# Residual products of the first batch moved behind z, and a new order of the work in every batch

**Profiler page.** The page is one execution under the profiler, slowest core; times in us unless marked ns, Lnnn a source line. Parts: engine busy times, 40 slices in busy tenths (PEclk is TensorE's granted clock), DMA queues, the critical chain, the costliest instruction groups (busy, mean ns, idle before and its releaser), DMA issues.

```text
span 518.5 us, 5660 instructions
## 1 busy us (share of the span) xinstructions
PE 441.4 (85%) x1728; PEld 193.9 (37%) x1728; DVE 463.9 (89%) x426; ACT 428.3 (83%) x819; POOL 421.4 (81%) x201
## 2 busy tenths in 40 slices
PE   7978878979999699978999699978999699658785
PEld 6433222422363135422363135422363135312563
DVE  6789699989998999989998999989898999999953
ACT  3589896799979997999979997999979996797532
POOL 8679899889888887889888897889888887998500
PEclk9999797997999799997999799998999899877998
DMA  8061608300660027500660026500670026400000
GB/s 241 11 121 43 162 8 221 96 1 1 162 160 24 1 48 172 126 0 1 161 166 21 1 48 166 131 0 1 163 162 22 0 47 166 113 14 6 1 21 21
DMA packets 27390, 39.29 MB, mean 76 GB/s; under 512 B 3832, under 2 KB 10072, under 8 KB 27360
## 3 DMA queue, kind: packets, MB, share of 16 engines
q1 hardware_dynamic: 25168, 38.38, 30.5%
q10 hardware_dynamic: 2192, 0.55, 0.5%
HBM read 3.27 MB, written 2.10 MB: 10 GB/s over the span
## 4 chain that ended last, share of the span: by engine, by line
ACT 31%; DVE 28%; PE 24%; issue 13%; DMA 2%; SPq 1%; POOL 1%; POOLq 0%; DVEq 0%; ACTq 0%
DVE state L1442 17%; ACT decay_ps L817 11%; DVE state L1452 6%; PE dense_ps L571 4%; PE dense_ps L578 3%; PE y_ps L489 2%; ACT L817 2%; PE dense_ps L518 2%; ACT squares L907 2%; DVE g L1460 2%; ACT L846 1%; ACT z_abs L854 1%; ACT x L823 1%; PE dense_ps L516 1%; PE y_ps L487 1%
## 5 line engine op out<-in xcount | busy, mean ns | idle before, releaser
L1442 DVE TENSOR_TENSOR_SCAN state<-decay_ps,prod 128x512 f32<-128x512 f32 x256 | 297.3, 1207 | 26.8 <-ACT decay_ps L817 19.9
L1216 POOL TENSOR_TENSOR prod<-du_rep,b_rep 128x2048 f32<-128x2048 f32 x62 | 281.5, 4542 | 17.8 <-DVE state L1442 16.6
L817 ACT ACTIVATE decay_ps<-delta_rep,a_neg 128x512 f32<-128x512 f32 x252 | 165.5, 687 | 18.6 <-DVE state L1442 16.9
L1452 DVE TENSOR_TENSOR state<-state,c_ps 128x1536 f32<-128x1536 f32 (+1 forms) x63 | 117.8, 1869 | 1.7 <-PE c_ps L473 0.4
L489 PE MATMUL y_ps<-state,gather 128*32 128x512 f32 x504 | 78.8, 701 | 8.5 <-POOL state L1247 6.6
L1247 POOL TENSOR_TENSOR state<-state,c_rep 128x512 f32<-128x512 f32 x48 | 61.3, 1277 | 0.5
L516 PE MATMUL dense_ps<-h_t,tap_t 128*128 128x512 f32 x128 | 58.4, 598 | 1.1 <-ACT h_t L891 1.1
L473 PE MATMUL c_ps<-bc,pick 64*128 64x512 f32 x64 | 33.4, 522 | 29.8 <-DVE state L1452 29.8
L473 PEld LDWEIGHTS c_ps<-bc,pick 64*128 64x128 f32 x64 | 12.5, 196 | 71.2 <-DVE state L1452 48.9
L516 PEld LDWEIGHTS dense_ps<-h_t,tap_t 128*128 128x128 f32 x128 | 23.2, 189 | 30.1 <-issue 30.1
L817 ACT ACT_TABLE_LOAD x24 | 30.8, 1283 | 0.4
(11 more groups left out here) (212 smaller groups left out, 691.7 us busy)
## 6 DMA issues: line engine op xcount, KB each, us to landing
du_rep<-z_wm SPq DMA_DIRECT2D x64, 256.0 KB, 4.5
delta_rep<-z_ln SPq DMA_DIRECT2D x64, 256.0 KB, 4.6
out_dram<-y_out SPq DMA_DIRECT2D x7, 256.0 KB, 2.2
state<-L_attn_in_proj_w_in ACTq DMA_DIRECT2D x1, 256.0 KB, 3.3
x_all<-L_attn_x_in SPq DMA_DIRECT2D x1, 256.0 KB, 3.8
state<-L_ffn_w_gate_in SPq DMA_DIRECT2D x1, 192.0 KB, 9.3
state<-L_ffn_w_up_in SPq DMA_DIRECT2D x1, 192.0 KB, 3.5
state<-L_ffn_w_down_in SPq DMA_DIRECT2D x1, 192.0 KB, 4.5
```

Source lines behind the costliest of these rows:

```text
L817: A(decay_ps[n % DECAYS][:, :], decay_ps[n % DECAYS][:, :] if spread_first else delta_rep[:, h, c, :], ACT.Exp, scale=a_neg[:, col:col + 1 ...
L1216: TT(prod[quad % 2][:, :, :], du_rep[:, h, :, :], b, ALU.mult).then_inc(prod_ready, 1)
L1442: dve.tensor_tensor_scan(state[n // BLOCKS % 2][:, n % BLOCKS, :], decay_ps[n % DECAYS][:, :], prod[n // BLOCKS % 2][:, n % BLOCKS, :], 0. ...
L1452: TT(state[quad % 2][:, mine, :], state[quad % 2][:, mine, :], c_ps[:, :].unsqueeze(1).broadcast_to([P, BLOCKS - mine.start, T]), ALU.mult ...
```

**Starting point.**

- time, median of 3 runs: 519.96 us (519.75 to 520.17)
- the profiled execution's own time: 520.37 us
- its span: 518.5 us
- VectorE busy: 463.9 us (89%)
- TensorE busy: 441.4 us (85%)
- ScalarE busy: 428.3 us (83%)
- GpSimd busy: 421.4 us (81%)
- granted TensorE clock, mean: 0.934 of full speed
- chain that ended last: ACT 31%, DVE 28%, PE 24%, issue 13%, DMA 2%

**Reference program.**

```python
h = x * rsqrt(mean(x * x, -1) + 1e-5) * norm_w
xs, res = split(h @ in_proj_w.T, 2)
u = silu(causal_conv(xs, conv_w) + conv_b)              # 4 taps
delta, Bm, Cm = split(u @ x_proj_w.T, [64, 80])
delta = softplus(delta @ dt_proj_w.T + dt_b)             # "z" before the softplus
A = -exp(A_log)
# over the 512 steps, for each of 256 x 16 states:
state = exp(delta * A) * state + delta * u * Bm
y = sum_n(state * Cm) + u * D
a = (y * silu(res)) @ out_proj_w.T + x
x1 = layernorm(x + a)
f = (silu(x1 @ gate.T) * (x1 @ up.T)) @ down.T           # int weights / 127
out = layernorm(x1 + f)
```

**Patch.** The residual products of batch 0 leave the list of head jobs. They run behind z, before b0, into a decay bank and the bank of C; ScalarE copies them raw to SBUF, and one Silu over both halves is done later, in the first batch. The xb product waits for each half of u by itself. The turning of the A_log weights is parted from that of the output weights. The mean squares of batches 6 and 7 move from the head into the first batch. The banks of the dense jobs and the order of the instructions on TensorE, ScalarE, GpSimd and VectorE are new in the first, the middle and the last batches. The diff is cut: of the first batch only the new orders of ScalarE and VectorE are shown, and GpSimd's order and the last batch are left out.

```diff
-    "first": ("h xs0 xs1 res0 res1 xd z0 z1 gate0 gate1 gate2 b0 b1 d0 b2 d1 b3").split(),
-    "mid": ("h proj xs0 res0 xs1 res1 xd z0 z1 x1 gate0 gate1 d0 gate2 up0 up1 d1 b0 b1 up2 b2 b3 down").split(),
+    "first": ("h xs0 res0 xs1 res1 xd z0 z1 gate0 b0 gate1 gate2 b1 d0 d1 b2 b3").split(),
+    "mid": ("h proj xs0 res0 xs1 res1 xd z0 z1 x1 gate0 gate1 d0 gate2 up0 up1 d1 b0 up2 b1 b2 b3 down").split(),
...
-BANK = {"h": 0, "xs0": 1, "proj": 0, "xs1": 2, "res0": 0, "res1": 1, "xd": 2, "z0": 0, "z1": 2,
-"x1": 0, "gate0": 1, "up0": 1, "gate1": 0, "up1": 0, "gate2": 2, "up2": 0, "b0": 1, "b1": 0,
+BANK = {"h": 0, "xs0": 1, "proj": 2, "xs1": 0, "res0": 2, "res1": 1, "xd": 0, "z0": 2, "z1": 0,
+"x1": 1, "gate0": 1, "up0": 1, "gate1": 0, "up1": 0, "gate2": 2, "up2": 2, "b0": 1, "b1": 0,
...
-HEAD_JOBS = ["h", "xs0", "res0", "xs1", "res1", "xd", "z0", "z1", "b0", "du0", "du1", "b1", "b2", "b3"]
+HEAD_JOBS = ["h", "xs0", "xs1", "xd", "z0", "z1", "b0", "du0", "du1", "b1", "b2", "b3"]
...
     def late_weights():
-        pe.wait_ge(ld_out, 32)
-        pe.wait_ge(al_sorted, 1)
-        e = HALVES * BLOCKS
-        for q in range(CHUNKS):
-            turn(y_ps[:, q * e:(q + 1) * e], al_q[:, q, :], ident[0:e, 0:e])
+        pe.wait_ge(a_exped, 1)
         for h in range(HALVES):
             last = turn(y_ps[:, (1 + h) * P:(2 + h) * P], out_raw[:, h * P:(h + 1) * P], ident[:, :])
         last.then_inc(wt_turned, 1)
...
+    def first_res():
+        pe.wait_ge(wt_taken, 3)
+        for h, ps in enumerate((decay_ps[2], c_ps)):
+            mm(ps[:, :], res_t[:, h, :], h_t[:, TAPS - 1:], start=True, stop=True).then_inc(res_full, 1)
...
+    def decay_weights():
+        pe.wait_ge(ld_out, 32)
+        pe.wait_ge(al_sorted, 1)
+        e = HALVES * BLOCKS
+        for q in range(CHUNKS):
+            last = turn(y_ps[:, q * e:(q + 1) * e], al_q[:, q, :], ident[0:e, 0:e])
+        last.then_inc(wt_turned, 1)
...
     def spread_delta(n):
         if n >= DECAYS:
             pe.wait_ge(scanned, n - DECAYS + 1)
+        if n == 2:
+            pe.wait_ge(res_held, 1)
         mm(decay_ps[n % DECAYS][:, :], spread[:, n, :], delta[:, 0, :], start=True, stop=True
            ).then_inc(delta_spread, 1)
...
     def spread_c(it, quad):
+        if it.k0 == 0 and quad == 0:
+            pe.wait_ge(res_held, 2)
...
         elif kind == "xd":
-            it.wait_taken(pe, "xs0")
-            it.wait_taken(pe, "xs1")
             for h in range(HALVES):
+                it.wait_taken(pe, f"xs{h}")
                 last = mm(ps[:, :], xb_t[:, h, :], u[it.next][:, h, :],
                           start=(h == 0), stop=(h == HALVES - 1))
...
         # TensorE
     def steady_batch(it):
-        stir(it, "h", 2)
+        stir(it, "h", 3)
         job(it, "h")
         sum_states(it, QUADS - 1, -1)
         spread_c(it, 0)
         job(it, "proj")
         job(it, "xs0")
-        spread_c(it, 1)
         job(it, "res0")
         sum_states(it, 0)
+        spread_c(it, 1)
         job(it, "xs1")
         job(it, "res1")
-        spread_c(it, 2)
         job(it, "xd")
         sum_states(it, 1)
+        spread_c(it, 2)
         job(it, "z0")
         job(it, "z1")
         spread_c(it, 3)
         sum_states(it, 2)
         job(it, "x1")
         sum_states(it, 3)
+        spread_c(it, 4)
         job(it, "gate0")
-        spread_c(it, 4)
         job(it, "gate1")
         job(it, "d0")
+        sum_states(it, 4)
         spread_c(it, 5)
-        sum_states(it, 4)
         job(it, "gate2")
         job(it, "up0")
         job(it, "up1")
         job(it, "d1")
+        sum_states(it, 5)
         job(it, "b0")
+        job(it, "up2")
+        spread_c(it, 6)
         job(it, "b1")
-        sum_states(it, 5)
-        job(it, "up2")
         job(it, "b2")
-        spread_c(it, 6)
         job(it, "b3")
         job(it, "down")
         spread_c(it, 7)
         sum_states(it, 6)
...
                 # TensorE, head
                     pe.wait_ge(wt_taken, 2)
-                if name == "res0":
-                    pe.wait_ge(wt_taken, 3)
                 if name == "xd":
...
                 if name == "z0":
+                    decay_weights()
+                if name == "b0":
                     late_weights()
-                if name == "b0":
+                    first_res()
                     pe.wait_ge(consts, 1)
...
         # ScalarE
     def steady_batch(it):
         scale_x(it)
-        exp_decays(it, 0, 1)
-        take_h(it)
-        exp_decays(it, 1, 4)
+        exp_decays(it, 0, 3)
         hold_c(it, 0)
+        take_h(it, "h")
+        exp_decays(it, 3, 4)
         scale_y(it)
+        exp_decays(it, 4, 6)
         take_proj(it)
-        exp_decays(it, 4, 8)
+        exp_decays(it, 6, 7)
         means(it)
+        exp_decays(it, 7, 8)
+        squares1(it)
+        exp_decays(it, 8, 10)
         hold_c(it, 1)
-        squares1(it)
-        exp_decays(it, 8, 11)
+        exp_decays(it, 10, 11)
         silu(it, "xs", u, 0)
         silu(it, "res", sres, 0)
         silu(it, "xs", u, 1)
         silu(it, "res", sres, 1)
-        exp_decays(it, 11, 13)
+        exp_decays(it, 11, 14)
         take_xd(it)
-        exp_decays(it, 13, 16)
+        exp_decays(it, 14, 15)
         hold_c(it, 2)
+        exp_decays(it, 15, 17)
         z_parts(it, 0)
+        normalise(it)
+        exp_decays(it, 17, 18)
         z_parts(it, 1)
-        normalise(it)
-        exp_decays(it, 16, 17)
         z_exp(it)
-        exp_decays(it, 17, 19)
+        exp_decays(it, 18, 19)
         z_sum(it)
         take_x1(it)
-        exp_decays(it, 19, 21)
+        exp_decays(it, 19, 22)
         z_error(it)
-        exp_decays(it, 21, 22)
+        exp_decays(it, 22, 23)
         z_log(it)
-        exp_decays(it, 22, 24)
+        exp_decays(it, 23, 24)
         take_delta(it, 0)
         take_gate(it, 0)
         take_gate(it, 1)
         take_gate(it, 2)
         exp_decays(it, 24, 28)
         take_delta(it, 1)
+        exp_decays(it, 28, 29)
         take_b(it, 0)
         take_b(it, 1)
-        exp_decays(it, 28, 30)
+        exp_decays(it, 29, 31)
         take_b(it, 2)
-        exp_decays(it, 30, 31)
         take_b(it, 3)
         exp_decays(it, 31, 32)
         take_down(it)
         squares2(it)
...
     def head(it):
-        for name, dst, h in (("xs", u, 0), ("res", sres, 0), ("xs", u, 1), ("res", sres, 1)):
-            silu(it, name, dst, h)
+        silu(it, "xs", u, 0)
+        silu(it, "xs", u, 1)
...
+        act.wait_ge(wt_turned, 5)
+        A(a_exp[:, :], y_ps[:, 0:CHUNKS * HALVES * BLOCKS], ACT.Exp).then_inc(a_exped, 1)
...
-        act.wait_ge(wt_turned, 5)
-        A(a_exp[:, :], y_ps[:, 0:CHUNKS * HALVES * BLOCKS], ACT.Exp).then_inc(a_exped, 1)
...
+        hold_res(0)
...
+    def hold_res(h):
+        act.wait_ge(res_full, h + 1)
+        A(sres[0][:, h, :], (decay_ps[2], c_ps)[h][:, :], ACT.Copy).then_inc(res_held, 1)
...
+    def silu_res():
+        act.wait_ge(res_held, 2)
+        A(sres[0][:, :, :], sres[0][:, :, :], ACT.Silu).then_inc(res_ready, 1)
...
         # ScalarE, the new order of the first batch
+    def first_batch(it):
+        scale_x(it)
+        second_half(Iteration(-1))
+        exp_decays(it, 0, 2)
+        hold_res(1)
+        exp_decays(it, 2, 3)
+        take_b(Iteration(-1), 1)
+        late_copy()
+        take_b(Iteration(-1), 2)
+        exp_decays(it, 3, 4)
+        hold_c(it, 0)
+        take_h(it, "h")
+        exp_decays(it, 4, 6)
+        take_b(Iteration(-1), 3)
+        second_log()
+        exp_decays(it, 6, 11)
+        hold_c(it, 1)
+        exp_decays(it, 11, 12)
+        silu(it, "xs", u, 0)
+        silu(it, "res", sres, 0)
+        silu(it, "xs", u, 1)
+        hold_c(it, 2)
+        silu(it, "res", sres, 1)
+        silu_res()
+        take_xd(it)
+        exp_decays(it, 12, 14)
+        z_parts(it, 0)
+        exp_decays(it, 14, 16)
+        z_parts(it, 1)
+        z_exp(it)
+        exp_decays(it, 16, 17)
+        z_sum(it)
+        exp_decays(it, 17, 18)
+        take_weights(it, 0)
+        exp_decays(it, 18, 20)
+        take_weights(it, 1)
+        exp_decays(it, 20, 21)
+        take_b(it, 0)
+        exp_decays(it, 21, 23)
+        z_error(it)
+        take_weights(it, 2)
+        z_log(it)
+        exp_decays(it, 23, 24)
+        take_delta(it, 0)
+        exp_decays(it, 24, 27)
+        take_delta(it, 1)
+        exp_decays(it, 27, 29)
+        take_b(it, 1)
+        take_b(it, 2)
+        exp_decays(it, 29, 30)
+        take_b(it, 3)
+        exp_decays(it, 30, 32)
...
         # GpSimd
+    def late_root():
+        pool.wait_ge(ms_ready, 5)
+        TT(x_rs[:, (B - 2) * TILES:], x_ms[:, (B - 2) * TILES:], powm[:, (B - 2) * TILES:], ALU.pow
+           ).then_inc(rs_ready, 1)
...
         # VectorE
     def mean_square(n, lo, hi):
-        TT(x_sq[:, lo * M:hi * M], flat, flat, ALU.mult).then_inc(ms_step, 1)
```

(202 more changed lines are left out.)

51 lines of the change are left out of this document (6 added, 45 removed).

**Estimate beforehand.** The prediction took TensorE's chain of waits to bound the head and VectorE's work to leave little to win in steady batches. Head, first batch and middle batches summed as 519.96 - 1.7 + 0.7 - 1.8 = 517.2 us, range 512.5 to 521.5.

**After the run.** The edit cost 2.5% of the run time.

The changed kernel takes 532.41 us (median of 4 runs, 531.48 to 534.79) against 519.94 us: slower by a ratio of 1.0247, 95% interval 1.0209 to 1.0284, 12.5 us. The profiled execution took 531.51 us, its span is 529.5 us.

A forecast was written before the change was run, and what follows sets the result against it.

The forecast's parts named there:

- The late squares: First batch: two extra squares and row sums on VectorE, 4.1 us at most; with ScalarE's extra work, 0.7 us lost.
- 5.68 us of idle time: VectorE's idle time from 36 to 91 us, 55.00 - 49.32, much of it before the scans get going.
- the 1.35 us that the forecast took for a square: First batch, VectorE: each extra square takes 1.35 us at the most, with 0.70 us for its row sum.
- The middle batches: Six middle batches: the new order wins 0.3 us in each, 1.8 us, out of 3.97 us of VectorE idle per batch.
- the three decays in a row: Start of each middle batch: three decays ahead of the copy of h serve the scans, but delay h for the next convolution.
- strongest way to slower: Middle batches: VectorE waits for ScalarE once more each, 0.7 us, six times, 4.2 us, giving 523.2 us; no separate chance given.
- The head: Head, TensorE's chain: two residual products of 0.86 us each move behind z, into the wait for the softplus, winning 1.7 us.
- 1.7 us leaves the chain: Head: moving the residual products shortens the serial chain up to delta_rep's landing, counted as 1.7 us off the kernel's time.
- The worry about ScalarE's copies and the wide Silu: First batch: ScalarE gets two raw copies and a double-width Silu instead of two Silus, within the 0.7 us lost.
- The last batch: Last batch: VectorE is busy 56.60 of 57.00 us, so nothing is expected of its new order.

**Why the prediction was wrong.**

It forecast 517.2 us, a gain of 2.8, and the kernel took 532.4, outside the range and on the other side. Two causes of about the same size make nearly all of the 12.5 us: two mean squares that now run on VectorE beside GpSimd's products (undone alone, 5.2 us less) and a swap of two GpSimd lines in the middle batches (undone alone, 6.0 us less). The forecast saw neither.

**The late squares (forecast: with ScalarE's extra work 0.7 us lost; measured: 5.2 us).** The mean squares of batches 6 and 7 were counted as at most 4.1 us of VectorE work, to fall mostly into its 5.68 us of idle time. With them put back into the head the kernel took 527.2 us (525.2 to 529.2), 5.2 less; put alone into the kernel before, they cost 6.8. The amount of work was not the miss: unstretched it is 3.1 us, the scaling that the forecast left out included. Two steps behind it failed.

The first is the duration. A VectorE product of two SBUF operands, and a scaling of an SBUF operand, stood until GpSimd's running product ended, and GpSimd is in a product of 4.5 us for 36 of the 58.8 us of a middle batch. A square of 0.67 us took 3.65, the scaling of 4 numbers 3.65 instead of 0.17. In all VectorE spent 9.9 us on the two groups in the changed kernel, 6.8 of them stretch. The same amount of work with one operand in PSUM took 0.66, 0.69 and 0.16 us nearby, with GpSimd at work beside it. The trace of the kernel before had the effect already: the operation on z_e took 1.23 us beside a product and 0.42 where none ran, and the 1.35 us that the forecast took for a square began at 4.73 us beside a GpSimd operation that ran to 5.68.

The Trainium skill states the rule in "SBUF — State Buffer", Who interferes with whom: VectorE and GpSimd share a port pair that one of them holds for a whole instruction, and VectorE needs it for two SBUF inputs, when GpSimd reads SBUF too, or in a mode with two ports, which a tensor_scalar may enter, while a row sum never does. Beside GpSimd's products the traces agree in all three points (3.65 us for the square, 3.65 and 3.08 for the two tensor_scalar operations, 0.69 for the row sum). By that rule alone each stretched operation could cost up to a product's 4.5 us, an estimate, and the prediction should have given it as a rival. That the pair is held for the whole instruction, whatever GpSimd does, the traces don't bear out: a GpSimd power of 24 numbers a partition ran from 24.96 to 29.12 us in the kernel before, and VectorE products of two SBUF operands within it took 0.69 us each.

The second is the overlap. The forecast put much of the idle time before the scans get going, which the windows don't show: 4.33 of the 5.68 us is one wait for GpSimd's product ahead of scan 12, and the scans start at 32.31 us, before the window. So even work that isn't stretched was not hidden: the operations with the PSUM operand, 3.1 us, made the first batch 2.7 us longer. How the 5.2 us divide between the two steps isn't settled. By the first batch the late squares made it 68.4 us and the unstretched work 66.8, where it is 64.0 without either; by times it is 5.2 us against 1.4.

**The middle batches (forecast: 0.3 us won in each of six; measured: 3.2 us lost over the six).** The forecast weighed ScalarE's order and left out GpSimd's, where, among other changes that the diff leaves out, two lines were swapped: the product for the next batch now comes before the weighing for quad 6 of this one. The product waits for a transfer and takes 4.5 us, TensorE works in order and stood 1.7 us for the weighing in batch 2, and what queued behind it made VectorE wait 2.75 us for y (4.9 us over batches 2 to 5). With the swap alone undone the changed kernel took 526.4 us, 6.0 less, and batches 1 to 6 took 347.0 us together instead of 353.0 (349.9 before). So the rest of the new middle orders does win, 2.9 us over six batches against the forecast 1.8. Whether it wins by the three decays in a row, as the forecast had it, was not tried. The forecast did name a new wait in every middle batch as its strongest way to slower, 523.2 us, but looked for it at ScalarE, where the waits for decays in batches 2 to 5 went down, from 13.1 to 11.6 us; with the middle and last orders alone the kernel took 524.3.

**The start of the first batch (not in the forecast).** Scan 4 was put ahead of the first weighing, and VectorE stood 2.75 us for the product it needs. The operation on z_e, now behind it, fell into GpSimd's next product and took 3.08 us. GpSimd's product of quad 3 was put behind a weighing that waits for ScalarE's copy of C. With the squares, the swap and these three undone together the kernel took 520.8 us (518.0 to 521.7), so 11.6 of the 12.5 us lie in them. Undoing the squares and the swap one at a time gave 5.2 and 6.0 us, which leaves little for the start by times. By the traces it is more: the first batch went from 68.4 us to 64.0 with the squares in the head, and to 61.1 with the start undone too. Two traces of the same first batch differ by 1.3 us, so the share of the start isn't settled better than that.

**The head (forecast: 1.7 us; measured: about 0.8).** The chain was read rightly: without the residual products TensorE began z at 21.37 us instead of 23.00. Of those 1.63 us the first scan kept 1.36 (30.95 instead of 32.31). With the head's part alone the kernel took 519.7 us against 520.5 beside it, 0.8 us, which the interval can't tell from nothing. The step that failed is "1.7 us leaves the chain" as a gain in the end time. The worry about ScalarE's copies and the wide Silu was needless, as the first batch then took 58.9 us, not longer than before (59.6).

**The last batch** was forecast as without effect. From the first scan of batch 7 to the end it took 77.1 us instead of 76.7, so that held.

**What to carry to other kernels.**

Before work is moved to an engine with idle time, look up where in the timeline that time lies: 4.33 of 5.68 us were one wait, and 3.1 us of work put elsewhere cost 2.7. Then ask for each operation what it shares with its neighbour: beside a GpSimd that streams from SBUF, the VectorE products with a PSUM operand and the row sums of these kernels took their own time, and a square or a scaling with all its inputs in SBUF stood for as long as the neighbour's product still ran, however small it was. A swap of two lines on an engine off the critical path can cost much (6.0 us here), when an engine that works in order waits for the second line; check every such pair for a wait on a transfer in the line that now comes first. And undo the parts of a large reordering one by one: here the middle order with one swap undone was 0.5% faster than the kernel before, inside a change that was 2.5% slower.

**What the runs showed of the hardware.**

VectorE's busy time contains waiting: 59.05 us in a first batch, against 49.32 before, where the added work was 3.1 us. An operation on 4 numbers a partition can stand for 3.65 us and no idle time shows before it. GpSimd was held up too: the weighing of quad 5's block took 1.74 us instead of 1.27 while VectorE squared at 80.49 us, in the changed kernel. In the head of the kernel before one of three equal casts on GpSimd took 3.71 us, where the other two took 0.50, while VectorE squared six batches at once:

```profile
15.62 3.35 DVE L1350 TENSOR_TENSOR prod<-x_all 128x3072 f32<-128x3072 f32 x1
```

```profile
15.18 0.50 POOL L1193 CAST g_act<-state 128x384 f32<-128x384 int32 x1 [0.99 <-DMA state<-L_ffn_w_down_in]
15.62 3.71 POOL L1194 CAST g_act<-state 128x384 f32<-128x384 int32 x1
19.27 0.50 POOL L1195 CAST g_act<-state 128x384 f32<-128x384 int32 x1
```
